# mLSTM layer of a six-layer model: projections on fp32r halves, both halves of the forget sums in one product, heads taken two at a time, and a row's turn and the next row's gates issued ahead of its last values

**Profiler page.** How to read it: one execution, slowest core, us unless ns; L and a number is a source line. 1 busy time by engine, 2 the same in 40 slices (tenths; PEclk the granted TensorE clock), 3 DMA queues, 4 the chain that set the end, 5 groups by cost and what they waited for, 6 DMA issues and landing times. The chain is left out here.

```text
span 3014.1 us, 47144 instructions
## 1 busy us (share of the span) xinstructions
PE 2620.2 (87%) x15100; PEld 2005.3 (67%) x15100; DVE 1500.0 (50%) x4304; ACT 1161.7 (39%) x3286; POOL 614.8 (20%) x519
## 2 busy tenths in 40 slices
PE   8999999599999969999999996888878989747783
PEld 6666667466666658888888785656655555546673
DVE  2323322343344455555555886666655555464443
ACT  1221111365555513333333324354546556304541
POOL 0111111200000024444444331111110101003432
PEclk7766666799999979999999997888888788658987
DMA  2000010000000000000000010000000000302432
GB/s 84 5 6 3 3 70 0 11 5 3 3 3 3 1 22 27 21 26 21 26 21 26 22 68 1 1 0 0 0 8 8 7 3 3 119 0 74 114 89 70
DMA packets 30591, 73.82 MB, mean 24 GB/s; under 512 B 3241, under 2 KB 18985, under 8 KB 28978
## 3 DMA queue, kind: packets, MB, share of 16 engines
q1 hardware_dynamic: 24370, 64.43, 6.4%
q0 software_dynamic: 6144, 8.39, 1.5%
HBM read 62.33 MB, written 10.49 MB: 24 GB/s over the span
## 5 line engine op out<-in xcount | busy, mean ns | idle before, releaser
L854 ACT ACTIVATE work<-bank,work 128x256 f32<-128x256 f32 (+1 forms) x768 | 334.7, 450 | 279.8 <-DVE work L950 195.6
L1338 DVE SCALAR_TENSOR_TENSOR x_sb<-bank,work,x_sb 128x256 f32<-128x256 f32 x784 | 342.3, 478 | 45.2 <-DVE x_sb L1338 41.4
L730 PE MATMUL bank<-identf,work 128*128 128x128 f32 x1280 | 247.6, 321 | 96.6 <-DVE work L941 94.8
L1202 POOL TENSOR_TENSOR hl<-work,hh 128x512 fp32r<-128x512 f32 x164 | 212.2, 1294 | 441.2 <-ACT hh L1238 441.2
L730 PEld LDWEIGHTS bank<-identf,work 128*128 128x128 f32 x1280 | 161.9, 160 | 182.7 <-DVE work L941 125.4
L121 PE MATMUL bank<-xh,wl 128*128 128x512 f32 x656 | 262.9, 401 | 22.4 <-DVE work L1349 21.7
L122 PE MATMUL bank<-xl,wh 128*128 128x512 f32 x656 | 258.9, 395 | 0.0
L123 PE MATMUL bank<-xh,wh 128*128 128x512 f32 x656 | 256.7, 391 | 0.0
L710 PE MATMUL bank<-work 64*128 64x256 f32 (+2 forms) x1536 | 225.1, 418 | 20.2 <-DVE y L279 18.3
L941 DVE TENSOR_SCALAR work<-work 128x256 f32<-128x256 f32 (+1 forms) x768 | 234.9, 348 | 13.5
L318 POOL TENSOR_TENSOR rstd<-veps,minus_half 128x2 f32<-128x2 f32 x32 | 22.4, 701 | 1028.6 <-DVE veps L294 1028.6
(11 more groups left out here) (286 smaller groups left out, 5771.9 us busy)
## 6 DMA issues: line engine op xcount, KB each, us to landing
w_ec<-in_w_ec SPq DMA_DIRECT2D x8, 2048.0 KB, 8.6
work<-in_w_moe SPq DMA_DIRECT2D x41, 384.0 KB, 3.1
w_x<-in_w_x SPq DMA_DIRECT2D x1, 4096.0 KB
rowT<-in_ctxT SPq DMA_DIRECT2D x16, 256.0 KB, 2.6
w_s<-in_w_s SPq DMA_DIRECT2D x1, 2560.0 KB, 8.8
w_ml<-in_w_ml SPq DMA_DIRECT2D x1, 2064.0 KB, 8.0
rowT<-in_xT SPq DMA_DIRECT2D x8, 256.0 KB, 2.7
x_sb<-in_x SPq DMA_DIRECT2D x1, 2048.0 KB
```

Of the source, the lines that this page charges most:

```text
L730: mm = pe.transpose(tp[i % 2][:, (sb_ * TB + tb) * P:(sb_ * TB + tb + 1) * P], Pr[:, i % 4, tb * T + sb_ * P:tb * T + (sb_ + 1) * P], iden ...
L854: ins = nc.scalar.activation(Pr[:, i % 4, tb * T:tb * T + n], sbank(i // 2, i % 2)[:, tb * T:tb * T + n], ACT.Exp, bias=negmax[:, i, tb:tb ...
L1202: nc.gpsimd.tensor_tensor(hl[:, i % 2, :], hid[:, i % 2, :], hh[:, i % 2, :].bitcast(F32), ALU.subtract).then_inc(hl_ready, 1)
L1338: ins = nc.vector.scalar_tensor_tensor(out=x_sb[:, tile, :], in0=bank[4 + (i * downs(kind) + d) % 4][:, x * D:(x + 1) * D], scalar=cw[:, t ...
```

**Old kernel.**

| what | before |
| --- | --- |
| median of 3 runs | 3011.3 us |
| profiled execution | 3016.1 us, span 3014.1 us |
| TensorE (PE) busy | 2620.2 us, 87% |
| VectorE, ScalarE, GpSimd busy | 50%, 39%, 20% |
| mLSTM layer, from the first matmul to the copy of the last turned row | 9.75 us to 553.25 us |
| start of a row's gates (fifth row shown apart by four rows) | 197.54 us and 463.27 us, so 66.4 us a row |
| in the row that starts at 197.54: gates, projections, AT, mix | 3.5 us, 14.4 us, 0.6 us, about 9.9 us |
| mean granted TensorE clock over the whole span | 0.849 of full |

**Computes.**

```python
q = x @ Wq.T; k = (x @ Wk.T) / 8; v = x @ Wv.T         # 8 heads of 64
i_g = exp(x @ Wi.T + bi); f_g = exp(x @ Wf.T + bf); o_g = sigmoid(x @ Wo.T + bo)
def step(carry, inp):                                    # over time
    C = f * C + i * (v outer k);  n = f * n + i * k
    h = (C @ q) / max(|n . q|, 1) * o
hn = layernorm(hs) * ln_g + ln_b                         # over the 512 of a token
x = layernorm(x + hn @ W_out.T)
```

**Modification.** Weights and rows are split into an fp32r high half and an fp32r low half (ScalarE casts, VectorE or GpSimd subtracts), and each fp32 product of the gates and projections becomes three fp32r products (`split3`). The weights now land in five pieces in the memory of a later layer's weights, which are loaded afterwards. `F_both` holds the high half of F in partitions 0 to 7 and the low half in 32 to 39, zeros between, so that one product with `pick_r` (64 partitions) gives their sum; the mask of both blocks is added in one product. Heads are issued by twos: `decays` of both, `scores` of both with the heads' products alternating, then `values` of the pair before. `fb` gets both banks of `st`, `sc` both of `pj`, and PT four buffers in place of two. The turn of the row before and the gates of the next row come ahead of the row's last values. VectorE's work between rows is put in another order, and VectorE takes over the ln_g and ln_b scaling of one of the two blocks. The cut diff (empty lines are left out; `split3` stands in the kernel above or is as here):

```diff
-            E, PT = cut(7184, 2, 384), cut(7952, 2, 384)
+            E, PT = cut(7184, 2, 384), cut(9536, 4, 384)
...
-            fb, sc = (st[1], pj[0]), (st[0], pj[1])
+            fb, sc = st, pj
             HB = 384
+            w_in = w_x0[:, 0:KC * 2064].rearrange("p (c m) -> p c m", c=KC)
+            wh, wl = (v[:, :].rearrange("p (c m) -> p c m", c=KC) for v in ml_ws)
+            xh, xl = ml_xs
+            spans = [(2048, 2064), (0, 512), (512, 1024), (1024, 1536), (1536, 2048)]
+            part_in = [sem(f"ml_part_in{n}", ml_sems) for n in range(len(spans))]
...
-                    sync.dma_start(w_ml[:, :, :], a["w_ml"]).then_inc(w_ml_in, 16)
                     sync.dma_start(rowT[:, :, :], a["xT"][0]).then_inc(s["row_in"], 16)
+                    for (m0, m1), landed in zip(spans, part_in):
+                        sync.dma_start(w_in[:, :, m0:m1], a["w_ml"][:, :, m0:m1]).then_inc(landed, 16)
...
+                    sync.wait_ge(s["row_low"], 1)
+                    sync.dma_start(rowT[:, :, :], a["xT"][1]).then_inc(s["row_in"], 16)
+                    sync.wait_ge(s["w_low"], len(spans))
                     sync.dma_start(w_x0[:, :], a["w_x0"]).then_inc(x0_in, 16)
...
+                    def gates(b, where):
+                        if where == FIRST:
+                            pe.wait_ge(s["w_low"], 1)
+                        pe.wait_ge(s["row_low"], b + 1)
                         L.tp.wait_free(pe, "project", b, where, 0)
                         for j, w0 in enumerate((2048 + 8, 2048)):
                             for c in range(KC):
-                                mm = pe.matmul(tp[0][0:8, j * T:(j + 1) * T], w_ml[:, c, w0:w0 + 8], rowT[:, c, :],
-                                               start=(c == 0), stop=(c == KC - 1))
+                                mm = split3(pe, tp[0][0:8, j * T:(j + 1) * T], [v[:, c, w0:w0 + 8] for v in (wh, wl)],
+                                            [v[:, c, :] for v in (xh, xl)], c == 0, c == KC - 1)
                         mm.then_inc(L.tp.full, 1)
...
+                    def project(b, where):
+                        need(pe, s["prob_ready"], b * MH)
                         for k in range(4):
+                            if where == FIRST and k % 2 == 0:
+                                pe.wait_ge(s["w_low"], 2 + k // 2)
                             L.pj.wait_free(pe, "project", b, where, k)
                             for j in range(2):
                                 m = (2 * k + j) * P
                                 for c in range(KC):
...
+                                    mm = split3(pe, pj[k % 2][:, j * T:(j + 1) * T],
+                                                [v[:, c, m:m + P] for v in (wh, wl)],
+                                                [v[:, c, :] for v in (xh, xl)], c == 0, c == KC - 1)
...
+                                pe.wait_ge(s["w_low"], 2 + k // 2)
                             L.pj.wait_free(pe, "project", b, where, k)
                             tb, w0 = k % 2, (1024 if k < 6 else 1536)
                             for c in range(KC):
-                                mm = pe.matmul(pj[k % 2][:, :], rowT[:, c, tb * P:(tb + 1) * P],
-                                               w_ml[:, c, w0:w0 + 512], start=(c == 0), stop=(c == KC - 1))
+                                mm = split3(pe, pj[k % 2][:, :], [v[:, c, tb * P:(tb + 1) * P] for v in (xh, xl)],
+                                            [v[:, c, w0:w0 + 512] for v in (wh, wl)], c == 0, c == KC - 1)
                             mm.then_inc(L.pj.full, 1)
...
+                    def decays(b, p):
+                        need(pe, s["exp_ready"], b * MH + 2 * p)
+                        for j in range(2):
+                            h = 2 * p + j
+                            pe.matmul(fb[j][:, 0:T], pick_r[:, h, :], F_both[:, 0:T], start=True, stop=False)
+                            pe.matmul(fb[j][:, T:T + P], pick_r[:, h, :], F_both[:, P:T], start=False, stop=False)
+                            diag = fb[j][:, :].rearrange("p (t s) -> p t s", s=P)[:, 0::2, :]
+                            pe.matmul(diag, identb, hide_st.rearrange("p (o s) -> p o s", o=1).broadcast_to([P, TB, P]),
+                                      start=False, stop=True).then_inc(s["fb_full"], 1)
+                    def scores(b, p):
+                        need(pe, s["prob_ready"], b * MH + 2 * p)
+                        for t0, o in ((0, 0), (P, T)):
+                            for j in range(2):
+                                r = 64 * j
+                                mm = pe.matmul(sc[j][:, o:o + T - t0], kT[r:r + MD, p, t0:t0 + P],
+                                               qT[r:r + MD, p, t0:T], start=(o == 0), stop=(o > 0))
+                                if o:
+                                    mm.then_inc(s["st_full"], 1)
+                    def values(b, p):
+                        need(pe, s["pv_taken"], b * NP + p - 1)
+                        for j in range(2):
+                            h = 2 * p + j
+                            pe.wait_ge(s["prob_ready"], b * MH + (h + 1))
+                            for tb in range(TB):
+                                o = (j * TB + tb) * (MD + 1)
+                                for sb_ in range(tb + 1):
+                                    c = tb * P if sb_ == 0 else T
+                                    mm = pe.matmul(pv[p % 2][:, o:o + MD + 1], PT[:, h % 4, c:c + P],
+                                                   V[:, sb_, h, :], start=(sb_ == 0), stop=(sb_ == tb))
+                            mm.then_inc(s["pv_done"], 1)
+                    mix = mix_pe(pe, L, hn, hnT, w_mo, lambda b: pe.wait_ge(s["hn_ready"], b * 2 + 2))
+                    turn = turn_pe(pe, L)
+                    def heads(b, where, more=True):
+                        for k in (6, 7):
                             L.pj.wait_taken(pe, "project", b, where, k)
...
+                        if where != FIRST:
+                            for k in range(TB):
+                                L.pj.wait_taken(pe, "mix", b - 1, LOOP, k)
+                        L.tp.wait_taken(pe, "project", b, where, 0)
+                        for p in range(NP):
+                            decays(b, p)
+                            scores(b, p)
+                            if p:
+                                values(b, p - 1)
+                        if where != FIRST:
+                            turn(b - 1, LOOP)
+                        if more:
+                            gates(b + 1, LOOP)
+                        values(b, NP - 1)
+                    gates(0, FIRST)
+                    project(0, FIRST)
+                    heads(0, FIRST)
+                    with pe.Fori(1, B - 1) as b:
+                        project(b, LOOP)
+                        mix(b - 1, LOOP)
+                        heads(b, LOOP)
+                    project(B - 1, LOOP)
+                    mix(B - 2, LOOP)
+                    heads(B - 1, LOOP, False)
+                    mix(B - 1, LAST)
+                    turn(B - 1, LAST)
...
+                    def high_row(b, where):
+                        if where != FIRST:
+                            act.wait_ge(L.pj.full, L.pj.at("project", b, LOOP))
+                        act.wait_ge(s["row_in"], (b + 1) * 16)
+                        nc.scalar.copy(xh[:, :, :], rowT[:, :, :]).then_inc(s["high"], 1)
                     def project(b, where):
-                        need(act, s["pv_done"], b * MH)
+                        act.wait_ge(s["scan_steps"], b * 2 + 2)
+                        nc.scalar.copy(F_both[0:8, :], F).then_inc(s["f_high"], 1)
                         for k in range(4):
                             L.pj.wait_full(act, "project", b, where, k)
                             dst = (qT if k < 2 else kT)[:, 2 * (k % 2):2 * (k % 2) + 2, :]
                             nc.scalar.mul(dst, pj[k % 2][:, :].rearrange("p (j t) -> p j t", j=2),
...
-                    def heads(b, where):
+                    def heads(b, where, more=True):
                         L.tp.wait_taken(act, "project", b, where, 1)
                         for h in range(MH):
+                            if more and h == 2:
+                                high_row(b + 1, LOOP)
                             act.wait_ge(s["fb_full"], b * MH + (h + 1))
...
                 def _(dve):
-                    dve.wait_ge(consts_in, 16 * 3)
+                    for n, (m0, m1) in enumerate(spans):
+                        dve.wait_ge(s["high"], 1 if n == 0 else n + 2)
+                        nc.vector.tensor_tensor(wl[:, :, m0:m1], w_in[:, :, m0:m1], wh[:, :, m0:m1].bitcast(F32),
+                                                ALU.subtract).then_inc(s["w_low"], 1)
...
+                    def scan(b, where):
+                        steps = Chain(dve, s["scan_steps"], b, 2)
```

(185 more changed lines are left out.)

70 lines of the change are left out of this document (19 added, 51 removed).

**Forecast.** TensorE was taken to bound the mLSTM layer; a row falls from 66.4 to about 49.8 us, 8 rows save 133 us, and 3011 - 133 gives about 2878 us. Predicted 2880 us, range 2785 to 2915.

**After the run.** New time over old: 0.941, so faster.

The kernel after takes 2835.5 us (median of 4 runs, 2833.4 to 2836.2) against 3012.6 us in the runs beside it: 0.941 of the time before, 95% interval 0.9395 to 0.9427. The 177 us all lie in the mLSTM layer: its last turned row is copied out at 373.65 us instead of 553.25, 179.6 us earlier.

A forecast was written before the change was run, and what follows sets the result against it.

The forecast's parts named there:

- the case of half clock: mLSTM heads: a pair falls from 9.64 to about 6.15 us without the clock's return; sum about 2878 us.
- the other case: mLSTM heads: denser work restores full clock, a pair takes 3.5 to 4 us, up to 230 us saved; 4 in 10.
- Heads bounded by TensorE, work spared comes off the end: mLSTM heads: TensorE busy 35.17 of 36.00 us, so spared work comes off almost whole; a row's heads save 14 us.
- The clock: mLSTM heads: granted clock 0.55 before; return to full, whole or in part, given 4 chances in 10.
- Split projections save 2 us a row: Row projections: 14.4 us become 11 us, but the first 2 to 3 us follow half-clocked work, so 2 us saved.
- Casting the weights at the start costs 2 us: Kernel start: casting and subtracting the weights costs 2 us more than it hides.
- Half the last scaling moved to VectorE saves 2.5 us: Layer's end: GpSimd's last scaling of 5.2 us is halved, 2.5 us less.
- Turn and gates: Between rows: gates save 0.6 us a row.
- The prediction's strongest way to the other side: Projections stay at half clock, 22 us, pair steps run serially, 9.6 us: 3070 us; slower given 0.03.

**Why the prediction was right in its direction and range, and where its sum was off.**

The forecast was 2880 us within 2785 to 2915; measured were 2835.5 us against 3012.6.

The range held because it was wide enough for both levels of the clock; the single number, 2880, belonged to the case of half clock, and the other case came.

**The main cause.** The mLSTM heads take 3.51 us a pair where they took 9.64, and it comes from two things together: less time for the same results on TensorE at the same clock, and a granted clock that went from 1.2 to 2.4 GHz in the heads of all rows but the first. Both hang mostly on the decays, that is, on spreading the forget sums by three products a head instead of six, with the high and low half of the sums stacked in one operand and both masks merged: with each head's decays put back to six products alone the kernel took 2955.4 us, 120 us more, with the heads' clock at 0.54. Of these 120 us some 33 are the products' own length at full clock; the other 87, by difference, are the clock. The remaining 57 us match what a pair still gains with the old products, 1.76 us or 56 us over 32 pairs. Of the 1.76 us, 1.58 come from the scores of two heads issued side by side from different halves of the array, which take the time of one: 1.58 us for two at half clock. The Trainium skill ("TensorE: Matmul & The Clock Gate", in the part on packing small matmuls) says that products with few rows run at the same time when each lies in its own row group; this trace agrees, 1.58 us for two where one took 1.58.

**Heads bounded by TensorE, work spared comes off the end.** Right. Decays at half clock were put at 0.85 us a head, scores at 1.5 and values at 2.94 us a pair, 6.15 us in all. The first row of the kernel after, still at half clock, shows 6.22: 0.94 a head, 1.58 and 2.75. That the total is so close is partly luck, since two terms were too small and one too large.

**The clock.** This is the step that failed. The likeliest case was half clock throughout the heads; full clock, in whole or part, was given 4 chances in 10, with 3.5 to 4 us a pair. It came in seven rows of eight, at 3.51 us. 28 pairs times 2.71 us are 76 us, more than the 44.5 us by which the forecast was high; the steps below took part of it back. So did a term of the sum: it counts every head before at 4.82 us, but each row's first head already ran at full clock, and a row's heads took 37.0 us (159.33 to 196.35) where the sum has 38.6. The Trainium skill (same page, part 1) says that the clock gate holds one of two levels, 1.2 and 2.4 GHz, and that the low one is its default; the same pair at 3.51 and 6.22 us in one trace, with granted clocks of 1.00 and 0.50, agrees on the two levels.

**Split projections save 2 us a row.** Wrong: a row's projections went from 14.4 to 15.4 us, 3 us a row more than forecast. The passes are as short as forecast, 0.12 us apart at full clock, but a wait was missed: ScalarE's cast of the forget sums stands ahead of its copies and waits for VectorE's scan, TensorE stands 2.15 us with both banks full, and the next 3.5 us run at half clock. With that cast put two copies later the projections took 11.4 us and the kernel 2818.6 us. With plain fp32 products in the same order the kernel took 2846.3 us, so all the split products bring here is 10.8 us; TensorE's wait was then 1.51 us and the clock stayed full behind it. The scan itself takes 2.33 us beside GpSimd's 2.37 us multiplication and 0.68 us without it, in the first row. The Trainium skill ("SBUF — State Buffer", in its summary of rules) says that when VectorE and GpSimd both read SBUF, VectorE with two inputs, the one issued second stands until the first is done; GpSimd's multiplication starts 0.58 us ahead, and the scan ends 0.54 us behind it, close to the 0.68 us it takes alone, which agrees.

**Casting the weights at the start costs 2 us.** Too small: the first head starts at 35.72 us instead of 28.65. The casting itself is hidden: TensorE's first gates start at 5.91 us, where they started at 9.75. But TensorE idles 11.11 us in the first row, because the scan that ScalarE's cast waits for is itself held until the x load has landed, at 21.9 us, and half clock follows. In the kernel before, VectorE waited for that load too, until 19.4 us, but TensorE went on with its projections. The place of the cast explains only part: with it two copies later TensorE still waits 1.93 and 8.04 us, and the first head starts at 33.45 us. The wait for the x load is what remains; with the scan free of it no kernel was run.

**Half the last scaling moved to VectorE saves 2.5 us.** Near: from VectorE's taking over the last head's values to the start of the last mix it was 12.66 us (527.39 to 540.05) and is 10.85 (350.12 to 360.97), 1.8 us less.

**Turn and gates.** The forecast was 0.6 us a row less. Turn and gates took 4.7 us at half clock (196.35 to 201.06) and take 2.3 us at full clock (224.47 to 226.81), so this gained more, mostly by the clock.

**The prediction's strongest way to the other side**, a slower kernel with projections at half clock and the four steps of a pair in series, did not come: TensorE runs without a gap within a pair.

**What stays open.** What in the heads' mix of products holds the clock up. With the halves padded to 64 partitions the kernel before kept its 4.84 us a head and 3009.2 us, so the count of partitions is not it. With the stacked decays issued twice the kernel took 2913.3 us, so thin products are not the only thing that loses it: in five rows the clock stayed full for 14.3 to 15 us and fell in the last pair, in three it fell within 3 us. A row of the kernel after reaches its turn 12.6 us behind its first decays, so that its heads are over sooner is a rival to what they are made of, and no run here separates the two. The stacked halves and the merged mask were only undone together; which of the two matters more wasn't tried. Nor was the kernel run with the new decays and the heads one by one, or with the earlier turn and gates put back: the new decays are shown to be needed for the full clock in this order, not to be enough for it.

**What to carry to other kernels.**

A stage in which TensorE is busy all the time can still run at half the granted clock, and then taking products away may pay twice: here three of a head's six less gave 33 us of work and 87 us of clock. Price such a change at both levels and look in the trace for the same work at each. And when an engine gets a new first step between stages, ask what that step waits for: every copy queued behind it waits too, and the idle TensorE can pay once more in the clock, as it did here behind a wait of 2.15 us, though not behind one of 1.51.

**What the runs showed that was not expected.**

- Scores of two heads take 0.86 us from start to start whether the heads alternate product by product or follow one another (2835.5 and 2837.5 us); before, with other products between them, one head alone took 0.84 to 0.89 us at full clock.
- Once low, the clock stayed low through a whole row's heads (first row of the kernel after, from 39 to 57 us, PE busy all along behind one 1.37 us wait); once high, it stayed high through seven rows' heads with the same products.
- A kernel whose heads run at full clock in part of the rows spreads: with the stacked decays doubled, four runs lay between 2893.2 and 2922.1 us, where the kernel after had 2833.4 to 2836.2.
- The 64-partition products take the time of the 8-partition ones: 0.38 us from start to start at half clock for 256 columns in both.
